# Attention over key chunks: two query blocks per step, row sums and weighted values issued two chunks later

## The diff under test

The eight PSUM tensors of one bank become four tensors of two banks. The attention loop goes over 16 chunks and treats both query blocks of a chunk together: one or two logits matmuls, one exponential of 128x1024 (of 128x512 for chunks 4 to 7, which only block 1 visits), and one mask multiplication (of 1024 columns for chunks 8 to 15, of 512 otherwise). The row sums and weighted values of a chunk are put into TensorE's program after the logits of the chunk two later; four slots of 1024 columns hold the exponentials. Both tails stand at the end of the head, one after the other, and both use the single reciprocal buffer and the single broadcast buffer. The weights of the next group and its K, Q and V wait for everything that TensorE has been given so far, and no longer for the last weighted-values matmul alone. An environment variable can turn off the thinning of TensorE's semaphore increments; by default the thinning stays on. Elsewhere only the way a PSUM bank is named differs.

```diff
-        pf = [es.enter_context(nc.psum_tensor(f"pf{i}", [128, 512], F32)) for i in range(8)]
+        PF = [es.enter_context(nc.psum_tensor(f"pfd{i}", [128, 1024], F32)) for i in range(4)]
+
+        def pf(i):
+            return PF[i // 2][:, (i % 2) * 512:(i % 2 + 1) * 512]
 
         def pbf(i):
-            return pf[i][:, :].bitcast(BF16)
+            return PF[i // 2][:, :].bitcast(BF16)[:, (i % 2) * 1024:(i % 2 + 1) * 1024]
...
-        ar.alloc("pt", NTC * 512 * 2, side="top")
-        pt = aview("pt", BF16, NTC * 512)
-        pt_guard = [list(epoch()) for _ in range(NTC)]
+        ar.alloc("pt", 4 * 1024 * 2, side="top")
+        pt = aview("pt", BF16, 4 * 1024)
+        pt_guard = [list(epoch()) for _ in range(4)]
...
                         T_k = emit("tensor",
                                    lambda e, _b=bank, _dc=dc, _hh=hh, _tb=tb: e.matmul(
-                                       pf[_b][:, :],
+                                       pf(_b)[:, :],
...
-            T_last_av = None
+            ch_set = [set(attn_chunks(j)) for j in range(2)]
             for hh in range(2):
+                head = 2 * g + hh
+                ready = {}
+                T_rs_last = {}
+                T_av_last = {}
+                pending = []
+
+                def emit_rs_av(c, _hh=hh):
+                    for j in (0, 1):
+                        if c not in ch_set[j]:
+                            continue
+                        first = c == 0
+                        last = c == 15
+                        slot = c % 4
+                        wrs = [ready[(c, j)]]
+                        if first:
+                            wrs += g_wait(f"pbank{4 + j}") + [("V", V_ones)]
+                        T_rs_last[j] = emit(
+                            "tensor",
+                            lambda e, _c=c, _j=j, _s=slot, _f=first, _l=last: e.matmul(
+                                PF[2][0:1, _j * 512:(_j + 1) * 512], ones_bf[:, :],
+                                pt[:, _s * 1024 + _j * 512:_s * 1024 + (_j + 1) * 512],
+                                start=_f, stop=_l),
+                            waits=wrs, inc="T")
+                        wav = g_wait(f"pbank{6 + j}") if first else []
+                        T_av_last[j] = emit(
+                            "tensor",
+                            lambda e, _c=c, _j=j, _s=slot, _f=first, _l=last, _h=_hh: e.matmul(
+                                PF[3][:, _j * 512:(_j + 1) * 512],
+                                v_g[:, _c * 256 + _h * 128:_c * 256 + (_h + 1) * 128],
+                                pt[:, _s * 1024 + _j * 512:_s * 1024 + (_j + 1) * 512],
+                                start=_f, stop=_l),
+                            waits=wav, inc="T")
+                    pt_guard[c % 4] = [("T", max(T_av_last.values()))]
+
+                for c in range(16):
+                    J = [j for j in (0, 1) if c in ch_set[j]]
+                    T_lg = 0
+                    for j in J:
+                        lb = 2 * (c % 2) + j
+                        T_lg = max(T_lg, emit(
+                            "tensor",
+                            lambda e, _lb=lb, _c=c, _hh=hh, _j=j: e.matmul(
+                                pf(_lb)[:, :],
+                                kT_g[:, _hh * T + _c * 128:_hh * T + (_c + 1) * 128],
+                                qT_g[:, _hh * TQ + _j * 512:_hh * TQ + (_j + 1) * 512],
+                                start=True, stop=True),
+                            waits=g_wait(f"pbank{lb}"), inc="T"))
+                    slot = c % 4
+                    wexp = [("T", T_lg)] + list(pt_guard[slot])
+                    if J == [0, 1]:
+                        S_ex = emit("scalar",
+                                    lambda e, _c=c, _s=slot: e.activation(
+                                        out=pt[:, _s * 1024:(_s + 1) * 1024],
+                                        in_=PF[_c % 2][:, :], func=AF.Exp, scale=SCALE),
+                                    waits=wexp, inc="S")
+                    else:
+                        S_ex = emit("scalar",
+                                    lambda e, _c=c, _s=slot: e.activation(
+                                        out=pt[:, _s * 1024 + 512:_s * 1024 + 1024],
+                                        in_=PF[_c % 2][:, 512:1024], func=AF.Exp, scale=SCALE),
+                                    waits=wexp, inc="S")
+                    for j in J:
+                        g_set(f"pbank{2 * (c % 2) + j}", "S", S_ex)
+                    mask_j = [j for j in J if c >= 4 * j]
+                    wmk = [("S", S_ex)] +                           ([("Lm", L_mask)] if g == 0 and hh == 0 and c == 0 else [])
+                    if mask_j == [0, 1]:
+                        V_mk = emit("vector",
+                                    lambda e, _c=c, _s=slot: e.tensor_tensor(
+                                        out=pt[:, _s * 1024:(_s + 1) * 1024],
+                                        in0=pt[:, _s * 1024:(_s + 1) * 1024],
+                                        in1=mask3[:, _c, :], op=ALU.mult),
+                                    waits=wmk, inc="V")
+                    else:
+                        mj = mask_j[0]
+                        V_mk = emit("vector",
+                                    lambda e, _c=c, _s=slot, _j=mj: e.tensor_tensor(
+                                        out=pt[:, _s * 1024 + _j * 512:_s * 1024 + (_j + 1) * 512],
+                                        in0=pt[:, _s * 1024 + _j * 512:_s * 1024 + (_j + 1) * 512],
+                                        in1=mask3[:, _c, _j * 512:(_j + 1) * 512],
+                                        op=ALU.mult),
+                                    waits=wmk, inc="V")
+                    for j in J:
+                        ready[(c, j)] = ("V", V_mk) if j in mask_j else ("S", S_ex)
+                    pending.append(c)
+                    if len(pending) >= 3:
+                        emit_rs_av(pending.pop(0))
+                while pending:
+                    emit_rs_av(pending.pop(0))
                 for j in range(2):
...
                     V_rc = emit("vector",
-                                lambda e, _pb=prs_b: e.reciprocal(recip_sb[:, :],
-                                                                  pf[_pb][0:1, :]),
-                                waits=[("T", T_rs)] + g_wait("recip_sb"), inc="V")
+                                lambda e, _j=j: e.reciprocal(
+                                    recip_sb[:, :], PF[2][0:1, _j * 512:(_j + 1) * 512]),
+                                waits=[("T", T_rs_last[j])] + g_wait("recip_sb"), inc="V")
                     T_bc = emit("tensor",
-                                lambda e, _pb=prs_b: e.matmul(
-                                    pf[_pb][:, :], ones_f32r[:, :], recip_sb[:, :],
-                                    start=True, stop=True),
+                                lambda e, _j=j: e.matmul(
+                                    PF[2][:, _j * 512:(_j + 1) * 512], ones_f32r[:, :],
+                                    recip_sb[:, :], start=True, stop=True),
                                 waits=[("V", V_rc)], inc="T")
                     g_set("recip_sb", "T", T_bc)
                     V_cp = emit("vector",
-                                lambda e, _pb=prs_b: e.tensor_copy(rb_sb[:, :], pf[_pb][:, :]),
+                                lambda e, _j=j: e.tensor_copy(
+                                    rb_sb[:, :], PF[2][:, _j * 512:(_j + 1) * 512]),
                                 waits=[("T", T_bc)] + g_wait("rb_sb"), inc="V")
-                    g_set(f"pbank{prs_b}", "V", V_cp)
-                    hc = 2 * g + hh
+                    g_set(f"pbank{4 + j}", "V", V_cp)
                     V_at = emit("vector",
-                                lambda e, _pb=pat_b, _hc=hc, _j=j: e.tensor_tensor(
+                                lambda e, _j=j, _hc=head: e.tensor_tensor(
                                     out=attnT[:, _hc * TQ + _j * 512:_hc * TQ + (_j + 1) * 512],
-                                    in0=pf[_pb][:, :], in1=rb_sb[:, :], op=ALU.mult),
-                                waits=[("T", T_av)], inc="V")
-                    g_set(f"pbank{pat_b}", "V", V_at)
+                                    in0=PF[3][:, _j * 512:(_j + 1) * 512],
+                                    in1=rb_sb[:, :], op=ALU.mult),
+                                waits=[("T", T_av_last[j])], inc="V")
+                    g_set(f"pbank{6 + j}", "V", V_at)
                     g_set("rb_sb", "V", V_at)
-                    T_last_av = T_av
             for nm in ("kT_rd", "qT_rd", "v_rd", "wq_s", "wk_s", "wv_s"):
-                g_set(nm, "T", T_last_av)
+                g_set(nm, "T", cnt["T"])
         V_attn_done = cnt["V"]
...
+        import os as _os
+        lazy_on = _os.environ.get("KLAZY", "1") == "1"
...
-        ops["tensor"] = new_tops
```

(24 more changed lines are left out.)

## The program it belongs to

```python
# B, T, D_MODEL = 4, 2048, 2048; NUM_HEADS, HEAD_SIZE = 16, 128
q = (query @ w_q + b_q).reshape(B_, T_, NUM_HEADS, HEAD_SIZE)   # k and v likewise
logits = jnp.einsum('bthd,bThd->bhtT', q, k) * jax.lax.rsqrt(jnp.float32(HEAD_SIZE))
logits = logits - 10000000000.0 * (1.0 - mask)                  # causal
weights = jax.nn.softmax(logits, axis=-1)
attn = jnp.einsum('bhtT,bThd->bthd', weights, v).reshape(B_, T_, NUM_HEADS * HEAD_SIZE)
out = attn @ w_o + b_o
...
hidden = jax.nn.silu(up_gate) * up_lin
hidden = fwht(hidden)
out = jnp.einsum('bsh,dh->bsd', hidden, W2)
...
x = x + _L0_attn_ref(_layernorm(x, axis=-1), ...)
x = x + _L0_ffn_ref(_layernorm(x, axis=-1), ...)
```

## The kernel as it stood

| what | number |
|---|---|
| times of two executions | 4895.91 and 5019.94 us (median 4957.93) |
| the profiled execution: its time | 4901.3 us |
| the profiled execution: span on the slowest core | 4899.6 us (cores 4881.5 to 4899.6 us) |
| TensorE matmul busy over the span | 2990.3 us (61%) |
| VectorE busy, ScalarE busy | 969.0 us (20%), 661.9 us (14%) |
| mean granted TensorE clock | 0.736 of full speed |
| logits matmul L419 | 448, mean 623 ns, no idle time before it |
| exponential L429 | 448, mean 597 ns, idle before it 1359.7 us, ended by L419 |
| mask multiplication L437 | 384, mean 425 ns, idle before it 1080.2 us, ended by L429 |
| row sum L453 | 448, mean 578 ns, idle before it 641.0 us, 581.9 of it ended by L437 |
| weighted values L460 | 448, mean 602 ns, no idle time before it |

### One profiled run, no edit

How to read it: one execution, slowest core, us unless ns; L and a number is a source line. 1 busy time by engine, 2 the same in 40 slices (tenths; PEclk the granted TensorE clock), 3 DMA queues, 4 the chain that set the end, 5 groups by cost and what they waited for, 6 DMA issues and landing times.

```text
span 4899.6 us, 36204 instructions; the slowest of 8 cores (4881.5 to 4899.6 us)
## 1 busy us (share of the span) xinstructions
PE 2990.3 (61%) x12544; PEld 1209.1 (25%) x12544; DVE 969.0 (20%) x1475; ACT 661.9 (14%) x1044; POOL 226.9 (5%) x237
## 2 busy tenths in 40 slices
PE   1175756557475757565571699999960023369696
PEld 0130302213030303022131344444420000024243
DVE  5511121211211121112104210111038810000000
ACT  1111111111111111111111000000000024410000
POOL 0000000000000000000000111111100000000000
PEclk9985756657575757566585799999985555589898
DMA  4310202020100101010262588888840089976565
GB/s 116 74 13 0 26 0 26 0 26 1 13 13 0 26 0 26 0 26 0 32 93 82 52 77 78 78 77 75 75 41 0 0 138 180 179 147 146 152 140 155
DMA packets 564638, 292.36 MB, mean 60 GB/s; under 512 B 433264, under 2 KB 547952, under 8 KB 558320
## 3 DMA queue, kind: packets, MB, share of 16 engines
q0 software_dynamic: 356112, 134.76, 26.2%
q1 hardware_dynamic: 208352, 155.29, 12.9%
HBM read 374.43 MB, written 50.33 MB: 87 GB/s over the span
## 4 chain that ended last, share of the span: by engine, by line
PE 53%; DMA 16%; DVE 16%; ACT 7%; issue 6%; DVEq 1%; ACTq 0%; SPq 0%; POOL 0%; POOLq 0%
PE pf L647 9%; PE pf L640 9%; DMA w2p<-arena 6%; ACT arena L429 5%; PE pf L453 5%; PE pf L773 5%; PE pf L339 5%; DMA arena<-w2p 5%; PE pf L460 5%; PE pf L390 5%; PE pf L419 4%; DVE arena L437 3%; DMA arena<-wk 3%; DVE arena L690 3%; DVE arena L685 3%
## 5 line engine op out<-in xcount | busy, mean ns | idle before, releaser
L640 PE MATMUL pf<-arena 128*128 128x512 bf16 x2048 | 777.9, 380 | 10.7 <-DMA arena<-w1t 10.7
L647 PE MATMUL pf<-arena 128*128 128x512 bf16 x2048 | 777.7, 380 | 4.1 <-DMA arena<-w3t 4.1
L453 PE MATMUL pf<-arena 128*1 128x512 bf16 x448 | 258.9, 578 | 641.0 <-DVE arena L437 581.9
L773 PE MATMUL pf<-arena 128*128 128x512 bf16 x2048 | 453.7, 382 | 60.7 <-DMA arena<-w2p 60.4
L713 PE MATMUL pf<-arena 128*128 128x512 bf16 x256 | 134.8, 602 | 549.8 <-DMA arena<-w2t 413.4
L429 ACT ACTIVATE arena<-pf 128x512 bf16<-128x512 f32 x448 | 267.5, 597 | 1359.7 <-PE pf L419 1359.7
L437 DVE TENSOR_TENSOR arena<-arena 128x512 bf16<-128x512 bf16 x384 | 163.4, 425 | 1080.2 <-ACT arena L429 1079.4
L339 PE MATMUL pf<-arena 128*128 128x512 bf16 x1024 | 240.9, 401 | 118.0 <-DMA arena<-wk 118.0
L453 PEld LDWEIGHTS pf<-arena 128*1 128x1 bf16 x448 | 35.4, 79 | 1016.0 <-issue 1016.0
L419 PE MATMUL pf<-arena 128*128 128x512 bf16 x448 | 278.9, 623 | 0.0
L773 PEld LDWEIGHTS pf<-arena 128*128 128x128 bf16 x2048 | 198.7, 98 | 315.9 <-issue 89.0
(11 more groups left out here) (55 smaller groups left out, 1787.3 us busy)
## 6 DMA issues: line engine op xcount, KB each, us to landing
arena<-w1t POOLq DMA_DIRECT2D x64, 512.0 KB, 9.0
arena<-w3t POOLq DMA_DIRECT2D x64, 512.0 KB, 11.2
arena<-w2t POOLq DMA_DIRECT2D x64, 512.0 KB, 8.1
w2p<-arena SPq DMA_DIRECT2D x64, 512.0 KB, 9.1
arena<-x SPq DMA_DIRECT2D x24, 1024.0 KB, 6.3
arena<-wq POOLq DMA_DIRECT2D x8, 1024.0 KB, 12.2
arena<-wk POOLq DMA_DIRECT2D x8, 1024.0 KB, 16.6
arena<-wv POOLq DMA_DIRECT2D x8, 1024.0 KB, 20.8
```

The lines of the kernel that those rows point to most:

```text
L453: lambda e, _c=c, _pb=prs_b, _f=first, _l=last: e.matmul(pf[_pb][0:1, :], ones_bf[:, :], pt[:, _c * 512:(_c + 1) * 512], start=_f, stop=_l),
L640: lambda e, _b=gate_b, _dc=dc, _qb=qb, _buf=buf: e.matmul(pf[_b][:, :], w1_sv[_buf][:, _dc * 128:(_dc + 1) * 128], xln2T3[:, _dc, _qb * 51 ...
L647: lambda e, _b=lin_b, _dc=dc, _qb=qb, _buf=buf: e.matmul(pf[_b][:, :], w3_sv[_buf][:, _dc * 128:(_dc + 1) * 128], xln2T3[:, _dc, _qb * 512 ...
L773: lambda e, _b=bank, _hb=hb, _buf=hbuf, _s=slot, _qb=qb: e.matmul(pf[_b][:, :], colh[_buf][:, (_hb % 32) * 128:((_hb % 32) + 1) * 128], hs ...
```

## Expected

A chain of waits was taken to bound attention before, the larger engine sum (TensorE's) after. Heads falling from 96 to 40 us gain 890 us, less 55 us for late weights: 4,900 becomes about 4,070 us; predicted 4,080, range 3,980 to 4,280.

## Timing with the edit

The edit saved 17.4% of the run time.

The changed kernel takes 4059.77 us in the median of 11 executions (4044.78 to 4303.45), the kernel before 4908.72 us in the median of 10 (4895.12 to 5019.94). The ratio is 0.8261, with a 95% interval of 0.8232 to 0.829. Some executions of every kernel here were disturbed and longer, with a lower clock on one or both dies, the profiled ones of the first two experiments among them; the ratios leave them out, and rows of those two are told with the clock that they ran at.

A forecast was written before the change was run, and what follows sets the result against it.

The forecast's parts named there:

- 890 us over 16 heads: Attention stage: each head 56 us shorter, times 16, gives 890 us gained.
- 55 us for weights that are loaded later: Next group's weights released only after the tails, some 8 us later in 7 groups: 55 us given back.
- The head before: Attention head before: 28 steps of 3.05 us plus 2 between-block gaps of about 5.3 us, 96 us.
- the 40 us: Attention head after: TensorE's 20 us, filling and draining about 6 us, two tails about 14 us.
- TensorE's sum: Changed head: 84 matmuls, some 12 slow at about 0.4 us and 72 fast at 0.213 us, 20 us.
- 17 us per head: ScalarE in the changed head: 12 wide and 4 narrow exponentials, 17 us, just below TensorE's sum.
- a wide exponential with its wait: ScalarE in the changed head: 1.2 us each, estimated from 0.60 us for 512 columns.
- cold start: TensorE after an idle stretch: clock needs about 5 us of work to rise, so some 12 matmuls run slow.
- Filling and draining the pipeline: Attention loop of the changed head: adds about 6 us.
- The two tails in sequence: End of the changed head: two tails, now strictly one after the other, take about 14 us.
- 835 us: Whole kernel: net gain of about 835 us, from 890 us gained and 55 us given back.

The follow-up runs named there:

- the first two experiments: Changed kernel with row sums and values right behind their own chunk's mask: 0.9769; kernel before with them two chunks later in the block: 0.8267.

## Looking back

### Why the prediction was right

The main cause of the 17% is the order of TensorE's program. In every trace here TensorE's matmuls start in the order of the program, so with row sum and values right behind their own chunk, it stood still while that chunk went through ScalarE and VectorE. Putting them behind the logits of the chunk two later fills this time: the idle time ahead of the 448 row sums fell from 641.0 to 3.5 us. With that reordering alone, on the kernel before, with narrow exponentials and one query block at a time, the time was 0.8267 of before (0.8243 to 0.8291); the whole change gives 0.8261. With everything but the reordering, it was 0.9769.

**The forecast.** 4,080 us with a range of 3,980 to 4,280 was predicted, 4059.77 us was measured. The prediction put one head of attention at 96 us before and 40 us after, so 56 us less and 890 us over 16 heads, and took off 55 us for weights that are loaded later. Averaged over the 16 heads of the profiled core, a head takes 93.5 us before and 37.8 us after (from its first logits to those of the next head, or to the end of its last broadcast where projections follow). That is 55.8 us less, 892 us in all. The saving was met this closely by luck in part: both heads were put some 2 us too long, and inside the 40 us larger errors cancel.

**The head before was too long by its steps without a mask.** All 28 steps of a head were priced at the 3.05 us of a masked step. Four of them have no mask, and these follow each other after 2.45 us:

```profile
646.99 0.63 PE L419 MATMUL pf<-arena 128*128 128x512 bf16 x1
...
649.44 0.63 PE L419 MATMUL pf<-arena 128*128 128x512 bf16 x1
```

With these four at 2.45 us the sum of 96 us becomes 93.6 us.

**TensorE's sum was too small.** The prediction priced all 84 matmuls of a head at 0.213 us at full clock, from a stretch of projections in which all have the same shape. In the attention loop every row sum has a one-column stationary operand, and the steps into and out of it take 0.31 us. Six matmuls take 1.69 us where the prediction had 1.28 us, and a single step of three takes 0.85 us; for the 12 paired and 4 single chunks of a head that makes 23.7 us, where 84 times 0.213 us is 17.9 us. When the row sums were widened to 128 columns, the six took 1.30 us, a head 34.2 us on average and the span fell by 65.0 us. The Trainium skill, "TensorEngine Tiling (Array Packing)", section "Key Properties", says that changing the tiling mode drains TensorE. The measured steps agree with that if one column counts as another mode; no run here shows which mode the operand was given.

**ScalarE was below TensorE, by more than forecast.** ScalarE was put at 17 us per head, just below TensorE's 20 us. It was busy for 14.68 us of a loop of 24.67 us. 1.2 us was estimated for a wide exponential with its wait; three that follow each other directly take 3.26 us, 1.09 us each, under TensorE's 1.69 us.

**Filling, cold start and tails were too large.** About 5 us of work at half clock were put at the start of every head. The first heads of seven of the eight groups have none of it: they follow projections and run at a granted clock of 1.00 throughout. The second heads have 3.8 to 7.9 us at a granted clock of 0.50. Filling and draining the pipeline was put at 6 us. Where a head ran at full clock throughout, its loop took 24.67 us, about 1 us more than the 23.7 us of its matmuls. So the loop came to about 26 us on average, as forecast (20 for the matmuls and 6 for filling and draining), because too low a price of the matmuls and too high a price of the rest cancel. The two tails in sequence were put at 14 us and leave TensorE without loop matmuls for about 12 us (353.87 to 365.79 in the first head); this is the 2 us by which the head is shorter than 40 us.

**The weights were given back, in another size.** The prediction took off 55 us because the next group's weights are released only after the tails, some 8 us later in 7 groups. Against the kernel before, the wait for the K weights grew from 118.0 to 148.4 us, by 30.4 us. The late release itself costs more: with the release put back to the last values matmul, and nothing else changed, the wait fell to 65.3 us and the ratio to 0.8095. With the early release the load takes as long after the last values as before: from the first group's last values matmul to the next K matmul it was 23.9 us before the change and 22.5 us with the release put back, against 31.2 us with the late one. But now both tails, about 12 us, lie in this time and cover the load, where before it was one. The heads' 892 us less these 30 us come within 6 us of the 856.4 us by which the span fell; the forecast had 835 us.

**Why pairing seems worth nothing.** Deferring alone and the whole change take the same time. Two parts of the change nearly cancel. The late release costs the 83 us that show in the wait; with the release at the last values, pairing and joined tails on top of deferring gain 1.7% of the time before (0.8267 to 0.8095). Part of this gain is the cover: the wait for the K weights with the early release was 118.0 us in the kernel before, 111.5 us with deferring alone, and 65.3 us with both tails behind the last values. How the rest divides into fewer fills and drains and wider instructions was not tried. Widening an exponential saves little by itself: one of 1024 columns takes 1.024 us and two of 512 take 1.194 us. The Trainium skill, "ScalarE: Activation LUTs", section "What ACT_TABLE_LOAD costs", gives 186 ns plus 0.833 ns per column for an instruction with immediate scale and bias; estimated from that, 612 and 1039 ns, which the trace's 597 and 1024 ns agree with to 15 ns.

**How much of it is the clock.** With deferring alone a step takes 1.48 us at half clock and 0.85 us at full clock, against 3.05 us before. So overlap gives the first 1.57 us of a step even at half clock, and the clock gives up to another 0.63 us. In the kernel before, the granted clock stayed at 0.50, the lower of its two levels, in a stretch of attention from 638.76 to 700.00 us, with TensorE's matmuls busy for 31.60 of 61.24 us. After the change it is 1.00 for the 20.18 us of the first group's second head in which TensorE is busy throughout, and for the whole loop of the head that follows the next projections (24.67 us, TensorE busy for 23.55 us).

### What to carry to other kernels

When an engine takes its work in program order and its row in the profile shows idle time ahead of one line, ended by another engine that is itself mostly idle, first look for independent work that could stand in front of that line; here moving two matmuls two chunks back did it, and widening the instructions of the other engines did not. When several waits are merged into one later semaphore, look at what was released by the old one: the line that released the weights after the last broadcast cost 83 us of waiting and 75 us of the span here. Price matmuls from rows of their own shape and neighbours, not from the fastest stretch of the kernel. Judge a sum by several instances of what it describes: the first head after the change took 39.8 us, close to the 40 us of the forecast, but it is the longest of 16, and their mean is 37.8 us.

### What was unexpected of the hardware

A matmul with a one-column stationary operand between 128-column ones costs about 0.2 us more at full clock than a 128-column one with as many moving columns: 0.31 us into it and out of it, against 0.21 to 0.22 us. Making the row sums 128 times as wide made the kernel 65.0 us shorter by the span. At half clock, with deferring alone, it took 0.56 us from logits into the row sum and 0.52 us out of it, against 0.40 us from values to logits.
